# A three-stage fused layer: later pair-sum stores, a smaller LoRA-A scratch, two z buffers, another ScalarE order

### Which function is being tuned?

```python
# layer 0
out = conv1d(x, weight, taps=9, pad=4, groups=4) + (c @ c_weight.T + bias)[:, :, None]
A_eff = einsum('bn,nri->bri', gate, lora_A);  B_eff = einsum('bn,nor->bor', gate, lora_B)   # 8 batches of 4 samples
x1 = x + out @ kernel + ffn_bias + B_eff (A_eff out) + lora_B_shared (lora_A_shared out)
# layer 1
att = softmax(mlp(embedding));  z = einsum('bk,koi->boi', att, weight) @ x1 + (att @ bias_k)
query = z @ Wq.T;  top-8 of 512 slots;  aux = softmax(scores) @ aux_values @ Wvd.T @ Wvu.T
out = x1 + z + gate(var(z), gelu(z @ Wu1.T + bu1)) * aux
```

### Which lines change?

- Front: the store of a pair's sums is issued one sample later, behind the load of x of that turn. The LoRA-A scratch holds only the 64 columns that differ between batches; the 64 shared ones are written once into `la`, and ScalarE copies the others from a staging tile `las`. The sums of the first kernel half come in eighths instead of quarters. ScalarE's and VectorE's casts of the first kernel tile move from the last four samples to the last two.
- Project: `zo` is doubled, with a semaphore for each store. ScalarE does the finish (copy of z, high half of y) ahead of the casts of a step. LoRA inputs are loaded in 32-row pieces, two steps later. The kernel sums of the second half come in 32 pieces of 128 columns instead of 16 of 256. `weights_low` moves from GpSimd to VectorE.

```diff
 # front, SyncE
+            def store_sums(p):
+                sp.wait_ge(s_ok, 4 * (p + 1))
+                sp.dma_start(scr["ca"][p, S2:S4 + 1].rearrange("o p f -> p o f"),
+                             sums[:, :, :, :].rearrange("p o k c -> p o (k c)")).then_inc(s_st, 16)
...
                     load_x(sp, a, xb, x_in, n + 2)
+                if n and n % 2 == 0:
+                    store_sums(n // 2 - 1)
                 sp.wait_ge(conv_out, GROUPS * (n + 1))
...
-                    sp.wait_ge(s_ok, 4 * (n // 2 + 1))
-                    sp.dma_start(scr["ca"][n // 2, S2:S4 + 1].rearrange("o p f -> p o f"),
-                                 sums[:, :, :, :].rearrange("p o k c -> p o (k c)")).then_inc(s_st, 16)
...
-                if n % 4 == 0 and n >= 4:
-                    b = n // 4
-                    sp.wait_ge(ax_mm, 2 * b)
-                    sp.dma_start(la[:, :, :].bitcast(F32), scr["la"][b]).then_inc(la_in, 16)
+                if n % 4 == 2 and n + 2 < N:
+                    b = (n + 2) // 4
+                    if b > 1:
+                        sp.wait_ge(la_ok, b - 1)
+                    sp.dma_start(las[:, :, :].bitcast(F32), scr["la"][b]).then_inc(la_in, 16)
 # front, ScalarE
+                if n >= 4 and n % 4 == 0:
+                    act.wait_ge(la_in, 16 * (n // 4))
+                    act.activation(la[:, :, 0:2 * R], las[:, :, :].bitcast(F32), ACT.Copy).then_inc(la_ok, 1)
...
 # project, ScalarE
-                if m:
-                    act.wait_ge(z_st, 16 * m)
-                    act.wait_ge(yz_out, m)
-                else:
+                if m >= 2:
+                    act.wait_ge(z_st[m % 2], 16 * (m // 2))
+                    act.wait_ge(yz_out, m - 1)
+                elif m == 0:
                     act.wait_ge(zb_in, 16)
...
+                for m in fin_at(s - 2):
+                    z_copy(m)
+                for m in fin_at(s):
+                    y_high(m)
                 if s < NSTEP:
                     if s + 2 < NSTEP:
                         high(s + 2)
...
-                for m in fin_at(s - 2):
-                    z_copy(m)
-                for m in fin_at(s):
-                    y_high(m)
 # project, GpSimd to VectorE
-            def weights_low(t):
...
+            def weights_low(t):
+                s = slice(2 * t, 2 * t + 2)
+                dve.wait_ge(w_hi, t + 1)
+                dve.tensor_tensor(wts[:, s, 1, :], wraw[:, s, 1, :], wts[:, s, 0, :].bitcast(F32),
+                                   ALU.subtract).then_inc(w_lo, 1)
```

More of the change, by code:

```diff
@@ L81, in front @@
         loraA = over("loraA", [P, NJ, KC, P], F32, 0)
-        aoutq = [over(f"aoutq{i}", [P, B, LQ, P], F32R, 2 + i) for i in range(2)]
+        aoutq = [over(f"aoutq{i}", [P, B, LQ, 2 * R], F32R, 2 + i) for i in range(2)]
         loraB = over("loraB", [P, NJ, L], F32, 0)
@@ L98, in front @@
         ash = early("ash", [P, KC, R], F32, 6)
-        ashh = early("ashh", [P, KC, R], F32R, 8)
-        ashl = early("ashl", [P, KC, R], F32R, 10)
+        las = early("las", [P, KC, 2 * R], F32R, 8)
         vpo = early("vpo", [P, NS // P * VB], F32, 12)
@@ L112, in front @@
         bias_bc = early("bias_bc", [N, C], F32, 15.5)
-        t3 = early("t3", [P, 2, BANK], F32, 0)
-        t2 = early("t2", [P, 2, BANK], F32, 4)
-        t4 = early("t4", [P, 2, BANK], F32, 8)
+        t3 = early("t3", [P, 1, BANK], F32, 0)
+        t2 = early("t2", [P, 1, BANK], F32, 2)
+        t4 = early("t4", [P, 1, BANK], F32, 4)
         T = at.sb("T", [P, GROUPS, NT, GC])
@@ L161, in front @@
         rk_mm, rk_ok = at.sem("rk_mm"), at.sem("rk_ok")
-        shared_ok = at.sem("shared_ok")
         fa_mm, fa_hi, fa_lo = at.sem("fa_mm"), at.sem("fa_hi"), at.sem("fa_lo")
         la_st = [at.sem(f"la_st{i}") for i in range(2)]
-        la_in = at.sem("la_in")
+        la_in, la_ok = at.sem("la_in"), at.sem("la_ok")
         lb_in = [at.sem(f"lb_in{i}") for i in range(NJ // 2)]
@@ L208, in store_la @@
                 sp.wait_ge(fa_lo, LQ * (t + 1))
-                sp.wait_ge(shared_ok, 2 * (t + 1))
-                sp.dma_start(la[:, LQ * t:LQ * (t + 1), :].bitcast(F32),
+                sp.dma_start(la[:, LQ * t:LQ * (t + 1), 0:2 * R].bitcast(F32),
                              aoutq[t % 2][:, 0, :, :].bitcast(F32)).then_inc(la_st[t % 2], 16)
@@ L247, in _ @@
                                  axs[p % 2][:, :, :]).then_inc(ax_st[p % 2], 16)
+            store_sums(NP - 1)
             for p in (N // 2 - 2, N // 2 - 1):
@@ L264, in _ @@
                                base=0, pattern=[[-1, P]], channel_multiplier=1).then_inc(id1, 1)
[L265 to L272, removed]
             pool.wait_ge(fa_mm, KC)
@@ L301, in _ @@
             pool.wait_ge(mk_st, 16)
-            for c in range(4):
-                k = slice(2 * c, 2 * c + 2)
-                pool.wait_ge(conv_mm, GROUPS * (14 + 3 * c))
+            for c in range(KH):
+                k = slice(c, c + 1)
+                pool.wait_ge(conv_mm, GROUPS * (13 + 2 * c))
                 for kh in range(2):
@@ L319, in _ @@
                     pool.dma_start(scr["kt"][0, o].rearrange("p (k d) -> p k d", k=KH)[:, k, :], sb).then_inc(t_st, 16)
-            pool.wait_ge(t_st, 256)
+            pool.wait_ge(t_st, 64 * KH)
             pool.wait_ge(vp_st, 16)
@@ L324, in _ @@
             pool.dma_start(k_raw[1][:, :, :].rearrange("p k d -> p (k d)"), scr["kt"][0, T2]).then_inc(t_in, 16)
-            pool.wait_ge(t_in, 272)
+            pool.wait_ge(t_in, 64 * KH + 16)
         @block.tensor
@@ L351, in lora_down @@
                 if b == 0:
+                    pe.wait_ge(w_lo, 2)
                     for i in range(2):
@@ L354, in lora_down @@
                 else:
-                    pe.wait_ge(la_in, 16 * b)
+                    pe.wait_ge(la_ok, b)
                 if p >= 2:
@@ L484, in first_kernel @@
                 if t == 0:
-                    act.wait_ge(t_st, 256)
+                    act.wait_ge(t_st, 64 * KH)
                 act.activation(kb_hi[:, k, :], kb[:, 0, k, :], ACT.Copy).then_inc(first_hi, 1)
@@ L494, in _ @@
             act.wait_ge(ash_in, 16)
-            act.activation(ashh[:, :, :], ash[:, :, :], ACT.Copy).then_inc(w_hi, 1)
+            act.activation(la[:, :, 2 * R:3 * R], ash[:, :, :], ACT.Copy).then_inc(w_hi, 1)
             for n in range(N):
@@ L519, in _ @@
                                        ACT.Copy).then_inc(fb_ok, 1)
-                if n >= N - 4:
-                    first_kernel(n - (N - 4))
+                if n >= N - 2:
+                    first_kernel(2 * (n - N + 2))
+                    first_kernel(2 * (n - N + 2) + 1)
             act.wait_ge(first_in, 32)
@@ L556, in a_low @@
                     dve.wait_ge(fa_hi, kc + 1)
-                    dve.tensor_tensor(o[:, :, kc % LQ, 2 * R:3 * R].rearrange("p b (j r) -> p j b r", r=R8),
+                    dve.tensor_tensor(o[:, :, kc % LQ, R:2 * R].rearrange("p b (j r) -> p j b r", r=R8),
                                       ps[6 + kc % 2][:, 0:NJ * NG].rearrange("p (j b r) -> p j b r", j=NJ, r=R8),
@@ L599, in _ @@
             dve.wait_ge(w_hi, 2)
-            dve.tensor_tensor(ashl[:, :, :], ash[:, :, :], ashh[:, :, :].bitcast(F32), ALU.subtract).then_inc(w_lo, 1)
+            dve.tensor_tensor(la[:, :, 3 * R:4 * R], ash[:, :, :], la[:, :, 2 * R:3 * R].bitcast(F32), ALU.subtract).then_inc(w_lo, 1)
             for n in range(N):
@@ L651, in _, with project @@
                                   ALU.subtract).then_inc(first_lo, 1)
-def project(nc, ps, a, scr, y_at, k_hi_t, k_lo_t, k_raw, a_hi_t, a_lo_t, a_raw, st_all, z0, wts, wraw):
+def project(nc, ps, a, scr, y_at, k_hi_t, k_lo_t, k_raw, a_hi_t, a_lo_t, a_raw, st_all, z0, z_at, wts, wraw):
     AR = 2 * R
@@ L680, in project @@
         yl = at.sb("yl", [P, HALF], F32R)
-        zo = at.sb("zo", [P, HALF])
+        zo = [at.sb(f"zo{i}", [P, HALF]) for i in range(2)]
         ag = [at.sb(f"ag{i}", [P, C]) for i in range(2)]
@@ L686, in project @@
         st = at.sb("st", [P, 2, 6])
-        axr = at.sb("axr", [P, 4, C])
-        axt = at.sb("axt", [P, 4, C])
+        axr = over("axr", [P, 4, C], F32, z_at + 4 * KB)
+        axt = over("axt", [P, 4, C], F32, z_at + 6 * KB)
         axp = at.sb("axp", [P, 8, C], F32R)
@@ L694, in project @@
         bias = at.sb("bias", [P, HALF])
-        tq = z0[:, :].rearrange("p (t d) -> p t d", d=BANK // 2)
+        tq = over("tq", [P, 8, P], F32, z_at)
         chain, spare, z_ps = ps[0:4], ps[4:6], ps[6:8]
@@ L710, in project @@
         stats, yz_out, kept = at.sem("stats"), at.sem("yz_out"), at.sem("kept")
-        z_st, yz_st = at.sem("z_st"), at.sem("yz_st")
+        z_st, yz_st = [at.sem(f"z_st{i}") for i in range(2)], at.sem("yz_st")
         block = ctx.enter_context(nc.Block())
@@ L772, in _ @@
             load_a(2)
+            load_a(3)
             for i in range(GP):
                 load_x(0, i, 0)
-            load_a(3)
             load_a(4)
```

(74 more changed lines are left out.)

### Where does the old version spend its time?

The page is one execution under the profiler, slowest core; times in us unless marked ns, Lnnn a source line. Parts: engine busy times, 40 slices in busy tenths (PEclk is TensorE's granted clock), DMA queues, the critical chain, the costliest instruction groups (busy, mean ns, idle before and its releaser), DMA issues. The chain is left out here.

```text
span 2723.2 us, 36348 instructions
## 1 busy us (share of the span) xinstructions
PE 2502.1 (92%) x13455; PEld 2166.2 (80%) x13455; DVE 1865.5 (69%) x2755; ACT 1060.4 (39%) x1470; POOL 455.7 (17%) x656
## 2 busy tenths in 40 slices
PE   6889887889989999999999999999966999999998
PEld 5769786868868778778787787887845999999997
DVE  4456786765676787776767777768664676676766
ACT  2223332333343443443544444435333444344443
POOL 0110332032234353301102002011032000000000
PEclk7789998989999999999999999999987999999999
DMA  6786987687688787876867768668553443444443
GB/s 245 238 264 257 344 324 291 243 267 240 222 283 292 243 311 265 278 261 220 284 232 251 254 229 268 235 223 278 204 195 141 151 172 140 170 154 166 157 150 128
DMA packets 189125, 630.93 MB, mean 232 GB/s; under 512 B 21544, under 2 KB 28688, under 8 KB 174256
## 3 DMA queue, kind: packets, MB, share of 16 engines
q1 hardware_dynamic: 137712, 420.22, 45.0%
q0 software_dynamic: 46688, 175.58, 18.9%
q10 hardware_dynamic: 4608, 33.56, 2.9%
HBM read 438.00 MB, written 190.22 MB: 231 GB/s over the span
## 5 line engine op out<-in xcount | busy, mean ns | idle before, releaser
L1138 PE MATMUL bank<-kh,proj_ah 128*128 128x512 f32 x1072 | 426.4, 398 | 6.4 <-DVE kl L1008 6.4
L1138 PE MATMUL bank<-kl,proj_ah 128*128 128x512 f32 x1072 | 425.9, 397 | 0.0
L1138 PE MATMUL bank<-kh,proj_al 128*128 128x512 f32 x1072 | 424.9, 396 | 0.0
L1300 PE MATMUL bank<-wts,att_zh 128*128 128x288 f32 x2048 | 363.7, 300 | 0.6 <-DVE att_zl L1485 0.6
L1300 PEld LDWEIGHTS bank<-wts,att_zh 128*128 128x128 f32 x2048 | 300.1, 189 | 3.6 <-DVE att_zl L1485 1.0
L1138 PE MATMUL bank<-kh,ah 128*128 128x512 f32 x720 | 282.9, 393 | 6.7 <-PEq L75 6.7
L1138 PE MATMUL bank<-kh,al 128*128 128x512 f32 x720 | 283.0, 393 | 0.0
L1138 PE MATMUL bank<-kl,ah 128*128 128x512 f32 x720 | 282.5, 392 | 0.0
L1008 DVE TENSOR_TENSOR kl<-kr,kh 128x1024 fp32r<-128x1024 f32 x220 | 274.2, 1253 | 0.5
L929 ACT ACTIVATE proj_ah<-proj_ar 128x1024 fp32r<-128x1024 f32 x134 | 141.6, 1058 | 298.9 <-DMA proj_ar<-scr_ca 298.9
L935 ACT ACTIVATE kh<-kr 128x1024 fp32r<-128x1024 f32 x220 | 225.3, 1049 | 68.8 <-DMA kr<-in_kernel 36.8
(11 more groups left out here) (250 smaller groups left out, 5027.0 us busy)
## 6 DMA issues: line engine op xcount, KB each, us to landing
proj_ar<-scr_ca SPq DMA_DIRECT2D x134, 512.0 KB, 5.0
kr<-scr_kt SPq DMA_DIRECT2D x124, 512.0 KB, 7.0
kr<-in_kernel SPq DMA_DIRECT2D x92, 512.0 KB, 5.5
ar<-scr_ca SPq DMA_DIRECT2D x88, 512.0 KB, 4.8
fr_xb<-in_xph SPq DMA_DIRECT2D x32, 1024.0 KB, 12.1
scr_ca<-fr_sums SPq DMA_DIRECT2D x16, 2048.0 KB, 7.7
scr_z<-proj_zo POOLq DMA_DIRECT2D x64, 512.0 KB, 5.6
att_yz<-scr_yz POOLq DMA_DIRECT2D x32, 1024.0 KB, 5.0
```

What stands on the lines that cost most here:

```text
L1138: mm = pe.matmul(out[:, :], lhs[s % NSLOT][:, kc, :], rhs[f % 2][:, kc, :], start=(ph in (0, 4, 5) and kc == 0 and lhs is a_hi_t and rhs i ...
L1300: mm = pe.matmul(u_ps[h][:, 0:HW], lhs[:, k, :], wts[:, k, w, h * HW:(h + 1) * HW], start=(k == 0 and lhs is zh and w == 0), stop=(k == KC ...
```

### How long did it take before?

| what | value |
|---|---|
| time before, median of 3 runs | 2722.76 us (2716.67 to 2723.35) |
| profiled execution, its own time | 2724.9 us |
| span of its profile | 2723.2 us |
| TensorE busy | 2502.1 us (92%) |
| VectorE busy | 1865.5 us (69%) |
| ScalarE busy | 1060.4 us (39%) |
| GpSimd busy | 455.7 us (17%) |
| mean DMA rate | 232 GB/s |
| TensorE busy, 500 to 550 us / 900 to 1000 us / 2000 to 2060 us | 40.40 / 94.07 / 19.29 us |
| VectorE, one subtraction of 128 x 1024 (L1008) | 1253 ns |

### Did it help?

Run time went down by 2.6%.

The changed kernel takes 2651.77 us, median of 4 runs (2643.76 to 2652.17), against 2721.11 us of the kernel before on the same chip: a ratio of 0.974 (95% interval 0.9717 to 0.9763). The span of its profiled execution fell from 2723.2 to 2650.3 us, by 72.9 us.

What follows compares the result with a forecast made beforehand. TensorE was taken to pace the two stages ending near 2060 us, so its idle time was priced: 28 + 16 + 10 = 54 us less, about 2669 us, range 2638 to 2710.

Steps and rivals of the forecast that it cites:

- 28 us in the projection: Projection: ScalarE's finish put first removes most of TensorE's 39.1 us wait for the low half; counted 28 us.
- 16 us at its end: End of projection: second z buffer and subtractions moved to VectorE return about 16 us of TensorE's 20.6 and 27.7 us waits.
- 10 us in the front: Front: pair sums stored after a load of x and LoRA-A traffic halved; same sums to move, so only 10 us.
- their transfers harmless: GpSimd's queue: kernel sums in eighths and more ax loads add transfers, off TensorE's path by several steps; no gain counted.
- The failed step: Projection: VectorE waited 36.8 us for ScalarE's high half; putting the finish first was to remove most of that.
- The way to a slower kernel that was named: Front: later-stored pair sums hold up VectorE and the convolution's eviction 4 us in 15 pairs; 2767 us; slower had 0.08.
- Its other half: Projection, same slower case: z's copy blocks ScalarE before the operand casts, so the projection gains nothing.

### Why the time fell, and where the prediction was right and wrong

The forecast was 2669 us, 54 us less, from three terms: 28 us in the projection, 16 us at its end, 10 us in the front. The kernel took 2651.77 us. The sum was near, but two of the three terms were wrong, in opposite directions: the front gave 65.4 us instead of 10, the projection lost 10.7 us instead of giving 28, and the end of the projection gave 19.5 us instead of 16. That the time came out within 17 us of the forecast is luck: the two errors cancel.

**The main cause is the front.** The projection's first matmul started 65.4 us earlier, and no part of this comes without the new order of the data on the DMA queue. With the store of the pair sums put back ahead of the load of x, and all else of the change kept, the last convolution started at 543.2 us instead of 473.2 us (539.9 us before), and the kernel took 2715.44 us against 2724.04 us of the kernel before. The forecast gave the front 10 us because "the queue has the same sums to move". It does, but that was not the question: TensorE waits for x, x is needed within one sample, and the sums are needed only in the next stage. Behind the sums, x took 12.1 us to land (median), ahead of them 9.2 us. The forecast treated a queue as an amount of work; here it was an order. That SyncE's list was also held by a wait for the sums mattered less: with that wait put back but the store left late, the last convolution started at 486.5 us, 13.3 of the 70.0 us between the kernels with the store put back and with the whole change. The order alone is not all: the later store without the rest of the change brought the last convolution to 505.0 us, 34.9 us of the 66.7.

**The kernel sums in eighths were not off TensorE's path.** The forecast called their transfers harmless and gave them no gain. With the later store alone the last convolution started at 505.0 us; with the eighths added to it, at 482.3 us. TensorE's wait for the low half of x fell from 39.0 to 18.0 us. Smoother loads were to bring x sooner, but ScalarE's wait for x did not fall (82.3 us with the quarters, 86.2 us with the eighths). The traces show another limit instead: beside GpSimd's subtractions for these sums, VectorE's subtraction that makes the low half of x, 0.68 us alone, took 2.28 us with pieces of 128 x 1024 and 1.17 us with pieces of 128 x 512. Between 270 and 430 us VectorE did 145 instructions with the quarters and 168 with the eighths in nearly the same busy time, 146.66 and 149.47 us. That this is the cause of the 22.7 us fits these numbers, but no run separates it from the loads, which became smaller and more evenly spaced with it. Without the later store the eighths and the smaller LoRA-A gave the front nothing (543.2 us): this limit could be seen only once the first was gone. The remaining 9.1 us fall to the smaller LoRA-A by difference and are not shown by a run of their own.

**The 28 us from ScalarE's order did not come.** TensorE's wait for the low half of y was 39.1 us before and 42.3 us after. With ScalarE's finish put back behind the casts the kernel was faster, 2639.38 us (ratio to the kernel before 0.9683, against 0.974 for the change), and that wait was 35.2 us. The failed step is that VectorE's wait for ScalarE's high half was taken for time that goes away with the order. It did go, from 36.8 to 6.5 us, but came back in the same list, at the high half of the streamed operands (the view of waits of the kernel after):

```profile
DVE proj_al L992 <- ACT proj_ah L919: 52.4, 14, 8.0
...
DVE al L992 <- ACT ah L919: 32.4, 9, 6.9
...
DVE proj_agl L1039 <- ACT proj_yh L942: 6.5, 4, 2.9
```

The first two were 16.7 and 7.3 us in the kernel before, so 84.8 us stand against 24.0. With the finish put back behind the casts the three were 21.5, 12.3 and 33.7 us. TensorE gets the low half when VectorE's list reaches it, whichever of its waits comes first. The timeline of the kernel after shows one such finish:

```profile
1444.46 0.68 DVE L1031 TENSOR_TENSOR proj_ya<-bank,proj_ya 128x512 f32<-128x512 f32 x1
...
1451.58 1.06 ACT L919 ACTIVATE proj_ah<-proj_ar 128x1024 fp32r<-128x1024 f32 x1 [7.33 <-DMA proj_ar<-scr_ca]
...
1452.67 1.23 DVE L992 TENSOR_TENSOR proj_al<-proj_ar,proj_ah 128x1024 fp32r<-128x1024 f32 x1 [7.53 <-ACT proj_ah L919]
...
1454.64 1.04 ACT L942 ACTIVATE proj_yh<-proj_ya 128x1024 fp32r<-128x1024 f32 x1
...
1462.82 1.22 DVE L1040 TENSOR_TENSOR proj_yl<-proj_ya,proj_yh 128x1024 fp32r<-128x1024 f32 x1
...
1464.09 0.79 PE L1107 MATMUL bank<-proj_yh,proj_agh 128*128 128x512 f32 x1 [6.27 <-DVE proj_yl L1040]
```

The high half of y is ready at 1455.7 us (1454.64 + 1.04). VectorE makes the low half only at 1462.82 us, because its own list has been behind since 1452.67 us: it waited 7.53 us there for a streamed operand that came late from HBM. In this finish, placing ScalarE's part earlier could not help, because VectorE's list keeps the subtraction behind that operand. The new order also has ScalarE wait for the product of z before it casts operands (331.5 us of such waits between 560 and 1950 us, against 139.9 us before and 105.2 us with the finish last). That ScalarE, held there, delays the operands and so makes the new order cost time fits these waits; the experiment shows the cost, not this link alone.

**A cost that the forecast did not have.** The projection became 10.7 us longer, and its start accounts for that: the change issues the second four loads of x of its first group one a step, while VectorE waits at the third step for all eight. In the kernel after:

```profile
515.67 1.22 DVE L998 TENSOR_TENSOR kl<-kr,kh 128x1024 fp32r<-128x1024 f32 x1
...
518.08 0.42 SPq L766 DMA_DIRECT2D proj_yb<-in_x  x1
...
532.19 1.23 DVE L1018 TENSOR_TENSOR proj_yb<-proj_yb,proj_bias 128x1024 f32<-128x1024 f32 x1 [15.30 <-DMA proj_yb<-in_x]
```

VectorE stands for 15.30 us, and TensorE waits 16.3 us for the kernel's low half that is next in VectorE's list. In the kernel before the two waits were 2.6 and 6.4 us. With those loads put back ahead of the steps (and one operand's load behind the first four), the projection took 1450.5 us instead of 1464.6 us and the kernel 2641.95 us, 84.4 us less than the kernel before, against 69.3 us for the change. The forecast had no term for these lines; they had to be read against the wait that counts all eight loads.

**The handover was right.** A second z buffer and the subtractions on VectorE were counted at 16 us; from the last projection matmul to the first transpose it fell by 19.5 us, from 54.5 to 35.0 us. TensorE's wait for z's copies fell from 20.6 to 6.6 us and its wait for the identity behind the subtractions from 27.7 to 18.4 us; the last four subtractions took 5.17 us on VectorE instead of 10.31 us on GpSimd. Neither part was run alone.

The way to a slower kernel that was named, VectorE held up at the next pair by sums stored too late, did not occur: VectorE waited only once, 1.3 us, for a store of the sums. Its other half, that ScalarE's blocking copy of z eats the projection's gain, agrees with what was measured.

### What carries over to other kernels?

On a queue that serves both a load that is needed next and a store that is needed much later, order them by need before counting bytes; then look again for what limits the stage, since the next limit shows only after the first is gone. When an engine falls behind, compare the time of the same instruction with and without another engine at work beside it, before blaming what it waits for. Before moving work earlier on one engine, follow its result through the list of the engine that consumes it, and see what the move puts behind it: a wait that goes at one place of the list can come back at another. When loads are spread out, check every wait that counts them all together.

### What did the runs show of the hardware?

VectorE's subtraction of 128 x 512 from two SBUF tiles took 0.68 us alone, 1.17 us beside GpSimd's subtractions of 128 x 512 and 2.28 us beside those of 128 x 1024; VectorE's eviction from PSUM between them stayed at 0.68 us.

The gains did not add up part by part. Eighths and small LoRA-A without the later store moved the last convolution by +3.3 us, the later store alone by -34.9 us, all together by -66.7 us. Between 270 and 430 us the changed kernel ran the DMA engines at a full share:

```profile
270.00:430.00 160.00, 156.39 (x1150) 154.85 (x1149) 151.43 (x170) 65.50 (x96) 80.29 (x87) 1.00 1.01 379
```

and the kernel before:

```profile
270.00:430.00 160.00, 130.16 (x885) 127.67 (x884) 119.93 (x132) 48.15 (x72) 54.90 (x43) 0.92 0.90 331
```

That is 379 GB/s, against 331 GB/s at a share of 0.90; in this stretch TensorE's granted clock was 1.00, its level of 2.4 GHz throughout, against a mean of 0.92 before, when it stood idle for 29.8 of the 160 us (160 - 130.16) instead of 3.6.
